# A bag-of-items network: the first layer with the weights held still and the hits streamed

## The chip, the cores and the metric

The kernel runs on all 8 cores of one Trainium2 chip. Each core takes 256 of the 2048 rows and computes them alone, with its own copy of the weights read from memory. The metric is the time of one execution in microseconds, that of the slowest core. Before the change it is 53.05 us, the median of three runs from 52.86 to 53.06.

## The reference

Each row of `r_x` holds 100 item numbers from 0 to 5000. They become a row of zeros and ones, 5001 long, in which a number that comes twice still counts once; the last column is dropped; two linear layers without a nonlinearity follow.

```python
bipr = jnp.zeros((b, n + 1), jnp.float32)           # b = 2048, n = 5000
bipr = bipr.at[jnp.arange(b)[:, None], x].set(1.0)
bipr = bipr[:, :-1]
h = bipr @ W1.T + b1                                # W1 is 256 x 5000
return h @ W2.T + b2                                # W2 is 625 x 256
```

Inputs and outputs are fp32.

## The kernel before, in words

A core's 256 rows are two tiles of 128 (`t` = 0, 1). The 5000 items, padded to 5120, are 40 blocks (`KT`) of 128 items; an item stands on one of 128 lanes (partitions) in one of the 40 blocks.

**Hits.** VectorE makes, from the item numbers, small fp8 codes for each row (`make_codes`, L273): in a first part each item's lane, in a second part its block. TensorE multiplies the two parts for one row (`count`, L351) and gets in PSUM, for 128 lanes by 40 blocks, how often each item occurs. Groups of 24 rows fill two PSUM banks; there are three such buffers, and six groups to a tile, twelve in all. ScalarE takes the sign of a group (L192), which turns counts into zeros and ones, and writes it into `hits`, as [lane, tile, block, row].

**W1 in two parts.** W1 comes in 11 chunks (`CUT`: two blocks, then nine chunks of four, then two) over SyncE's DMA queue into 8 slots. ScalarE (for some chunks VectorE, L281) rounds each chunk to the matmul type fp32r (the high part, L186); VectorE subtracts that from the chunk and rounds the rest (the low part, L285, semaphore `low_made`). Both parts lie side by side in `w1_parts`, as [lane, block, part, 256]. SyncE loads the last three chunks when a low part has freed their slot.

**First layer.** `first_layer(t, c)` (L355 to L365) multiplies, for each block of chunk `c`, the hits of tile `t` (stationary, 128 lanes by 128 rows) with both parts of W1 (moving, 512 columns: 256 high, 256 low). 40 such instructions for each tile add up in one PSUM bank `h_ps[:, t]`, the high sum in its left half, the low sum in its right half. The wait for the Signs stands at chunk 0 of each tile: six groups for tile 0, twelve for tile 1.

**From h to the output.** ScalarE copies the high sum out (`copy_high`, L197), VectorE adds the low sum (`add_low`, L293), TensorE transposes the two 128x128 halves (`transposes`, L370), and ScalarE adds b1 while it copies them out of PSUM (`add_b1`, L203). Then `h` is transposed, as the second layer needs it: `second_layer(n)` (L377) multiplies it, fp32, with W2, in five pieces of columns (300, 325, 295, 165, 165; two of tile 0, three of tile 1). VectorE adds b2 (L300), and SyncE stores each piece.

**Order on TensorE**, which is written out by hand (L381 to L406): 14 instructions on a unit matrix to warm up (`keep_warm`, L334; an fp32 one shows as two records), the counts of groups 0 to 7, chunk 0 of tile 0, the counts of groups 8 to 11, then the chunks, tile 0 ahead of tile 1, the transposes of tile 0 within the last chunks of tile 1, the first piece of the second layer, the transposes of tile 1, and the other pieces.

Of the kernel before, what the change touches and what calls it, by code (L numbers as in the profile page):

```python
# [5 lines left out]
P = 128  # L6
# [6 lines left out]
def bag_mlp_kernel(nc: bass.Bass, x_t: bass.AP, w1_lanes: bass.AP, b1: bass.AP, w2_t: bass.AP, b2: bass.AP,  # L13
# [7 lines left out]
    fp32, f32r = mybir.dt.float32, mybir.dt.float32r  # L21
    i32, fp8 = mybir.dt.int32, mybir.dt.float8e4
    ALU = mybir.AluOpType
    ACT = mybir.ActivationFunctionType

    M, ROWS = x_t.shape
    KT, D = w1_lanes.shape[1:]
    C = w2_t.shape[1]
    TILES = ROWS // P
# [3 lines left out]
    CUT = [0, *range(CHUNK // 2, KT, CHUNK), KT]  # L33
    NCH = len(CUT) - 1
    DC = D // P
# [13 lines left out]
    BANK = 512  # L49
    BR = BANK // KT  # L50
    GR = 2 * BR
    GROUPS = -(-P // GR)
# [4 lines left out]
    PIECES = [(t, cuts[i], cuts[i + 1]) for t, cuts in enumerate(CUTS) for i in range(len(cuts) - 1)]  # L57
# [5 lines left out]
    ctx = ExitStack()  # L63
    with ctx:
        def sb(name, shape, dt):
            return ctx.enter_context(nc.sbuf_tensor(name, shape, dt))

        def sem(name):
            return ctx.enter_context(nc.semaphore(name))
# [3 lines left out]
        w1_parts = sb("w1_parts", [P, KT, 2, D], f32r)  # L73
        hits = sb("hits", [P, TILES, KT, P], f32r)
# [8 lines left out]
        w2_sb = sb("w2_sb", [P, DC, C], fp32)  # L83
        b1_sb = sb("b1_sb", [P, DC], fp32)
        b2_sb = sb("b2_sb", [P, C], fp32)
        ident = sb("ident", [P, P], fp32)
        h_sb = sb("h_sb", [P, TILES, D], fp32)
        ht_sb = sb("ht_sb", [P, TILES, DC, P], fp32)
        y_sb = sb("y_sb", [P, TILES, C], fp32)

        counts = ctx.enter_context(nc.psum_tensor("counts", [P, BUFS, 2, BANK], fp32))
        h_ps = ctx.enter_context(nc.psum_tensor("h_ps", [P, TILES, BANK], fp32))

        x_landed = sem("x_landed")
        w_landed = [sem(f"w_landed{c}") for c in range(NCH)]
        w2_landed, b1_landed, b2_landed = sem("w2_landed"), sem("b1_landed"), sem("b2_landed")
# [5 lines left out]
        signed = sem("signed")  # L102
        high_act, high_dve = sem("high_act"), sem("high_dve")
        low_made = sem("low_made")
        first_done = sem("first_done")
        high_copied = sem("high_copied")
        h_ready = sem("h_ready")
        ht_done = sem("ht_done")
        ht_ready = sem("ht_ready")
        y_done = sem("y_done")  # L110
        y_ready = sem("y_ready")
        stored = sem("stored")
# [8 lines left out]
        def high_of(c):  # L121
            return w1_parts[:, CUT[c]:CUT[c + 1], 0, :]
# [4 lines left out]
        def wait_high(eng, c):  # L127

            if c in HIGH_DVE:
                eng.wait_ge(high_dve, HIGH_DVE.index(c) + 1)  # L130
            else:
                eng.wait_ge(high_act, HIGH_ACT.index(c) + 1)
# [12 lines left out]
            return src, dst  # L145


        def ht_bank(t, c):
            return counts[:, 2 * t, c, 0:P]

        def y_bank(n):

            t, first, last = PIECES[n]
            bank = [counts[:, 1, 0, :], counts[:, 1, 1, :], counts[:, 0, 0, :], counts[:, 0, 1, :], h_ps[:, 0, :]][n]
            return bank[:, 0:last - first]

        @block.sync
# [24 lines left out]
        @block.scalar  # L182
        def _(act):
            def split_high(c):
                act.wait_ge(w_landed[c], 16)
                nc.scalar.activation(high_of(c), landed_of(c), ACT.Copy).then_inc(high_act, 1)  # L186

            def sign(n):

                act.wait_ge(counted, n + 1)  # L190
                src, dst = group_of(n)
                nc.scalar.activation(dst, src, ACT.Sign).then_inc(signed, 1)  # L192

            def copy_high(t):

                act.wait_ge(first_done, t + 1)
                nc.scalar.activation(h_sb[:, t, :], h_ps[:, t, 0:D], ACT.Copy).then_inc(high_copied, 1)  # L197

            def add_b1(t):
                act.wait_ge(b1_landed, 16)  # L200
                for c in range(DC):
                    act.wait_ge(ht_done, DC * t + c + 1)
                    nc.scalar.activation(ht_sb[:, t, c, :], ht_bank(t, c), ACT.Identity,  # L203
                                         bias=b1_sb[:, c:c + 1]).then_inc(ht_ready, 1)

            split_high(0)
            for n in range(GROUPS):
                sign(n)
            split_high(1)
            for n in range(GROUPS, 2 * GROUPS):  # L210
                sign(n)
            for c in HIGH_ACT[2:]:
                split_high(c)
            copy_high(0)
            add_b1(0)
            copy_high(1)
            add_b1(1)

        @block.vector
        def _(dve):  # L220
# [64 lines left out]
                nc.vector.tensor_tensor(low_of(c), landed_of(c), high_of(c).bitcast(fp32),  # L285
                                        ALU.subtract).then_inc(low_made, 1)

            def add_low(t):

                dve.wait_ge(high_copied, t + 1)  # L290
                for c in range(DC):
                    half = h_sb[:, t, c * P:(c + 1) * P]
                    nc.vector.tensor_tensor(half, h_ps[:, t, D + c * P:D + (c + 1) * P], half,  # L293
                                            ALU.add).then_inc(h_ready, 1)

            def add_b2(n):
                t, first, last = PIECES[n]
# [23 lines left out]
            split_high(4)  # L321
            for c in range(3, NCH):
                split_low(c)
            add_low(0)
            add_low(1)
            for n in range(len(PIECES)):
                add_b2(n)

        @block.tensor
        def _(pe):  # L330
            def keep_warm(n):

                for _ in range(n):
                    nc.tensor.matmul(h_ps[:, 1, 0:P], ident[:, :], ident[:, :], start=True, stop=True)  # L334


            WARM = [0, 0, 0, 0, 0, 0, 0, 0, 0, 0, 0, 0]
            LAST = NCH - 3

            def count(n):  # L340
                t, g = divmod(n, GROUPS)

                end = min((g + 1) * GR, P)
                pe.wait_ge(coded, len(CODED[0]) * t + 1 + sum(r1 < end for _, r1 in CODED[t]))
                if n >= BUFS:

                    pe.wait_ge(signed, n - BUFS + 1)
                for r in range(end - g * GR):
                    row, at = g * GR + r, r % BR * KT
                    slices = codes8[0:M, row, P:4 * WORDS].rearrange("m (j n) -> m j n", j=SLICE_PLANES)  # L350
                    last = nc.tensor.matmul(counts[:, n % BUFS, r // BR, at:at + KT], codes8[0:M, row, 0:P],  # L351
                                            slices[:, :, 0:4 * TOPS], start=True, stop=True)
                last.then_inc(counted, 1)

            def first_layer(t, c):  # L355
                pe.wait_ge(low_made, c + 1)
                if c == 0:

                    pe.wait_ge(signed, (t + 1) * GROUPS)
                for k in range(CUT[c], CUT[c + 1]):  # L360
                    last = nc.tensor.matmul(h_ps[:, t, :], hits[:, t, k, :],  # L361
                                            w1_parts[:, k, :, :].rearrange("p a d -> p (a d)"),
                                            start=(k == 0), stop=(k == KT - 1))
                if c == NCH - 1:
                    last.then_inc(first_done, 1)  # L365

            def transposes(t):
                for c in range(DC):
                    pe.wait_ge(h_ready, DC * t + c + 1)
                    nc.tensor.transpose(ht_bank(t, c), h_sb[:, t, c * P:(c + 1) * P], ident[:, :]).then_inc(ht_done, 1)  # L370

            def second_layer(n):
                t, first, last = PIECES[n]
                pe.wait_ge(w2_landed, 16)
                pe.wait_ge(ht_ready, DC * (t + 1))
                for c in range(DC):
                    mm = nc.tensor.matmul(y_bank(n), ht_sb[:, t, c, :], w2_sb[:, c, first:last],  # L377
                                          start=(c == 0), stop=(c == DC - 1))
                mm.then_inc(y_done, 1)

            pe.wait_ge(ident_made, 2)  # L381
            keep_warm(14)
            for n in range(GROUPS + 2):
                count(n)
                keep_warm(WARM[n])
            first_layer(0, 0)
            for n in range(GROUPS + 2, 2 * GROUPS):
                count(n)
                keep_warm(WARM[n])
            first_layer(0, 1)  # L390
            first_layer(1, 0)
            first_layer(1, 1)
            for c in range(2, LAST):
                first_layer(0, c)
                first_layer(1, c)
            for c in range(LAST, NCH):
                first_layer(0, c)
            first_layer(1, LAST)
            first_layer(1, LAST + 1)
            transposes(0)  # L400
            for c in range(LAST + 2, NCH):
                first_layer(1, c)
            second_layer(0)
            transposes(1)
            for n in range(1, len(PIECES)):
                second_layer(n)  # L406


# [28 lines left out]
```

## Time and profile before

| | |
|---|---|
| median of three runs | 53.05 us |
| profiled execution | 52.65 us |
| its span on the slowest core (core 1), first to last instruction | 50.9 us |
| spans of the eight cores | 49.8 to 50.9 us |
| TensorE busy (matmuls) | 39.1 us, 77% |
| VectorE busy | 31.0 us, 61% |
| ScalarE busy | 20.8 us, 41% |
| DMA | 7.00 MB, mean 138 GB/s |

PE is TensorE's stream of matmuls, PEld its weight loads, which run beside the matmuls; DVE is VectorE, ACT is ScalarE. The page cuts the span into 40 slices of 1.27 us and gives each engine's busy share in tenths, and in the row PEclk the clock granted to TensorE in tenths of full speed. A matmul's record reaches past the start of the next one, since matmuls are pipelined: the time that one takes from the next is the distance of their starts, called a step here.

In the lists of work in order of time (the chain of waits and the timelines) a row has its start, its length, the engine with line and operation, the tiles written and read, and how many instructions are merged (x); in brackets stands the idle time ahead of it and what ended it. A line's own list gives shortest, median and longest duration in ns and the first and last start. In the list of stretches each engine's busy time in the stretch is followed by the number of its instructions; then come the granted clock (1.00 is full), the DMA share and GB/s.

### The profile page before, as it was taken

To read this page: it belongs to the slowest core of one execution; us is meant where nothing else is said; L and a number is where in the kernel's file an instruction comes from. 1 tells how busy PE (TensorE), PEld (TensorE's weight loads), DVE (VectorE), ACT (ScalarE), POOL (GpSimd) and SP (SyncE) were. 2 spreads that over 40 slices of the span, in tenths; PEclk is the share of its full clock that TensorE was granted. 3 is DMA by queue.
4 is the path that set the end of the run, shared out by engine and by line. 5 is a ranking of instruction groups with operands and counts; after the bars stand their busy time and mean duration, and the time that the engine had idled before them with its cause. 6 is when DMAs were issued, how large, how long until landed. Compare 5 with 4: busy or idle time off the path is not lost.

```text
span 50.9 us, 967 instructions; the slowest of 8 cores (49.8 to 50.9 us)
## 1 busy us (share of the span) xinstructions
PE 39.1 (77%) x388; PEld 32.9 (65%) x388; DVE 31.0 (61%) x85; ACT 20.8 (41%) x28; POOL 0.7 (1%) x6
## 2 busy tenths in 40 slices
PE   0899971819206958999999999999999997998000
PEld 0899962719106908997777888888888856677000
DVE  0059999999999999980899999900000303336200
ACT  4504025585990850999999920000000333400000
POOL 4100000000000000000000000000000000000000
PEclk9999999997555555555589999999999999999995
DMA  0399699999999781487998400000000000033610
GB/s 0 103 235 225 90 248 312 287 306 306 287 319 325 216 300 45 61 296 181 220 309 224 92 4 0 13 0 0 0 0 0 0 0 0 0 121 131 206 46 0
DMA packets 2978, 7.00 MB, mean 138 GB/s; under 512 B 442, under 2 KB 1182, under 8 KB 2974
## 3 DMA queue, kind: packets, MB, share of 16 engines
q1 hardware_dynamic: 2974, 6.95, 48.1%
q8 instruction: 3, 0.05, 0.3%
q14 instruction: 1, 0.01, 0.0%
HBM read 6.31 MB, written 0.64 MB: 137 GB/s over the span
## 4 chain that ended last, share of the span: by engine, by line
PE 53%; DVE 32%; DMA 4%; issue 1%; ACT 1%; DVEq 0%; ACTq 0%
PE h_ps L361 38%; DVE codes L273 20%; PE counts L377 8%; PE counts L351 6%; DMA x_sb<-x_t 4%; DVE planes L258 4%; DVE place L250 2%; ACT ht_sb L203 1%; DVE index L233 1%; DVE twice L239 1%; PE h_ps L377 1%; DVE w_parts L285 1%; PE counts L370 1%; DVE y_sb L300 1%; DVE wrap L232 1%
## 5 line engine op out<-in xcount | busy, mean ns | idle before, releaser
L361 PE MATMUL h_ps<-w_parts,hits 128*128 128x512 f32 x80 | 21.2, 426 | 0.0
L361 PEld LDWEIGHTS h_ps<-w_parts,hits 128*128 128x128 f32 x80 | 16.3, 208 | 3.4
L351 PE MATMUL counts<-codes 100*128 100x40 fp8e4 x256 | 8.5, 193 | 6.1 <-DVE codes L273 6.1
L192 ACT ACTIVATE hits<-counts 128x960 fp32r<-128x960 f32 (+1 forms) x12 | 9.8, 883 | 7.7 <-PE counts L351 7.7
L285 DVE TENSOR_TENSOR w_parts<-w_raw,w_parts 128x1024 fp32r<-128x1024 f32 (+1 forms) x11 | 11.8, 1122 | 1.6 <-ACT w_parts L186 1.6
L351 PEld LDWEIGHTS counts<-codes 100*128 100x128 fp8e4 x256 | 8.1, 105 | 7.1 <-DVE codes L273 7.1
L273 DVE TENSOR_SCALAR codes<-planes 100x288 int32<-100x288 int32 (+7 forms) x40 | 10.4, 394 | 0.1
L186 ACT ACTIVATE w_parts<-w_raw 128x1024 fp32r<-128x1024 f32 (+1 forms) x9 | 8.0, 976 | 2.2 <-DMA w_raw<-w_lanes 2.2
L293 DVE TENSOR_TENSOR h_sb<-h_ps,h_sb 128x128 f32<-128x128 f32 x4 | 1.0, 285 | 9.0 <-ACT h_sb L197 9.0
L334 PE MATMUL h_ps<-ident 128*128 128x128 f32 x28 | 5.2, 367 | 1.5 <-POOL ident L179 1.5
L334 PEld LDWEIGHTS h_ps<-ident 128*128 128x128 f32 x28 | 5.0, 279 | 1.5 <-POOL ident L179 1.5
L197 ACT ACTIVATE h_sb<-h_ps 128x256 f32<-128x256 f32 x2 | 0.8, 384 | 10.0 <-PE h_ps L361 10.0
L377 PE MATMUL counts<-w_sb,ht_sb 128*128 128x300 f32 (+3 forms) x16 | 4.1, 397 | 0.3 <-ACT ht_sb L203 0.3
L377 PEld LDWEIGHTS counts<-w_sb,ht_sb 128*128 128x128 f32 x16 | 2.8, 189 | 1.4 <-issue 0.7
L300 DVE TENSOR_TENSOR y_sb<-counts,b_sb 128x300 f32<-128x300 f32 (+3 forms) x4 | 1.8, 442 | 2.1 <-PE counts L377 2.0
L203 ACT ACTIVATE ht_sb<-counts,b_sb 128x128 f32<-128x128 f32 x4 | 1.3, 364 | 2.9 <-PE counts L370 2.9
L258 DVE TENSOR_TENSOR planes<-one,place 100x144 int32<-100x144 int32 (+3 forms) x4 | 2.2, 548 | 0.1
L232 DVE TENSOR_SCALAR wrap<-x_sb 100x128 int32<-100x128 int32 x2 | 0.4, 216 | 2.2 <-DMA x_sb<-x_t 2.2
L186 ACT ACT_TABLE_LOAD x1 | 1.3, 1283 | 0.7 <-PEq L430 0.7
L281 DVE CAST w_parts<-w_raw 128x1024 fp32r<-128x1024 f32 x2 | 1.4, 686 | 0.0
L250 DVE TENSOR_SCALAR place<-place 100x128 int32<-100x128 int32 x6 | 1.0, 220 | 0.0
L370 PE MATMUL counts<-ident,h_sb 128*128 128x128 f32 x4 | 0.8, 272 | 0.0
(16 smaller groups left out, 5.7 us busy)
## 6 DMA issues: line engine op xcount, KB each, us to landing
w_raw<-w_lanes SPq DMA_DIRECT2D x9, 512.0 KB, 10.3
w_sb<-w_t SPq DMA_DIRECT2D x1, 625.0 KB, 5.5
w_raw<-w_lanes SPq DMA_DIRECT2D x2, 256.0 KB, 3.2
b_sb<-b SPq DMA_DIRECT2D x1, 312.5 KB, 6.4
y<-y_sb SPq DMA_DIRECT2D x2, 82.5 KB, 3.1
y<-y_sb SPq DMA_DIRECT2D x1, 162.5 KB, 2.1
y<-y_sb SPq DMA_DIRECT2D x1, 150.0 KB, 1.8
y<-y_sb SPq DMA_DIRECT2D x1, 147.5 KB, 2.6
```

Source lines behind the costliest of these rows:

```text
L186: nc.scalar.activation(high_of(c), landed_of(c), ACT.Copy).then_inc(high_act, 1)
L192: nc.scalar.activation(dst, src, ACT.Sign).then_inc(signed, 1)
L203: nc.scalar.activation(ht_sb[:, t, c, :], ht_bank(t, c), ACT.Identity, bias=b1_sb[:, c:c + 1]).then_inc(ht_ready, 1)
L250: step(nc.vector.tensor_scalar(place[0:M, j, :], place[0:M, 0, :], 32 * j, None, ALU.bitwise_xor))
L258: n = step(nc.vector.tensor_tensor(planes[0:M, :, r0:r1], one[0:M, :].unsqueeze(2).broadcast_to([M, PLANES, r1 - r0]), place[0:M, :, r0:r1 ...
L273: last = nc.vector.tensor_scalar(codes[0:M, r0:r1, :].rearrange("m r (j b) -> m b j r", b=BITS)[:, b, 0:used, :], planes[0:M, 0:used, r0:r ...
L285: nc.vector.tensor_tensor(low_of(c), landed_of(c), high_of(c).bitcast(fp32), ALU.subtract).then_inc(low_made, 1)
L300: nc.vector.tensor_tensor(y_sb[:, t, first:last], y_bank(n), b2_sb[:, first:last], ALU.add).then_inc(y_ready, 1)
L334: nc.tensor.matmul(h_ps[:, 1, 0:P], ident[:, :], ident[:, :], start=True, stop=True)
L351: last = nc.tensor.matmul(counts[:, n % BUFS, r // BR, at:at + KT], codes8[0:M, row, 0:P], slices[:, :, 0:4 * TOPS], start=True, stop=True)
L361: last = nc.tensor.matmul(h_ps[:, t, :], hits[:, t, k, :], w1_parts[:, k, :, :].rearrange("p a d -> p (a d)"), start=(k == 0), stop=(k == ...
L377: mm = nc.tensor.matmul(y_bank(n), ht_sb[:, t, c, :], w2_sb[:, c, first:last], start=(c == 0), stop=(c == DC - 1))
```

## The change

The operands of the first layer trade places. The stationary operand is now a 128x128 block of one part of W1 (one half of the 256 outputs), the moving one the hits of all 256 rows. High and low part go into the same accumulator, `ht_ps[:, half]`, 256 columns wide, and what comes out is `h` transposed, 128 of its 256 columns on the partitions. `transposes`, `copy_high` and `add_low` are gone; `add_b1` reads the accumulator, on ScalarE for half 0 and on VectorE for half 1. TensorE waits for all twelve Signs ahead of the first layer, which no longer begins between the counts. In the last chunk half 0 is finished ahead of half 1. The second layer starts with half 0 of the first two pieces. The last piece's PSUM bank is another one.

```diff
-        h_sb = sb("h_sb", [P, TILES, D], fp32)
-        ht_sb = sb("ht_sb", [P, TILES, DC, P], fp32)
+        ht_sb = sb("ht_sb", [P, DC, ROWS], fp32)
...
-        h_ps = ctx.enter_context(nc.psum_tensor("h_ps", [P, TILES, BANK], fp32))
+        ht_ps = ctx.enter_context(nc.psum_tensor("ht_ps", [P, DC, BANK], fp32))
...
-            def copy_high(t):
-                act.wait_ge(first_done, t + 1)
-                nc.scalar.activation(h_sb[:, t, :], h_ps[:, t, 0:D], ACT.Copy).then_inc(high_copied, 1)
-            def add_b1(t):
+            def add_b1():
                 act.wait_ge(b1_landed, 16)
-                for c in range(DC):
-                    act.wait_ge(ht_done, DC * t + c + 1)
-                    nc.scalar.activation(ht_sb[:, t, c, :], ht_bank(t, c), ACT.Identity,
-                                         bias=b1_sb[:, c:c + 1]).then_inc(ht_ready, 1)
+                act.wait_ge(first_done, 1)
+                nc.scalar.activation(ht_sb[:, 0, :], ht_ps[:, 0, 0:ROWS], ACT.Identity,
+                                     bias=b1_sb[:, 0:1]).then_inc(ht_act, 1)
...
-            def add_low(t):
-                dve.wait_ge(high_copied, t + 1)
-                for c in range(DC):
-                    half = h_sb[:, t, c * P:(c + 1) * P]
-                    nc.vector.tensor_tensor(half, h_ps[:, t, D + c * P:D + (c + 1) * P], half,
-                                            ALU.add).then_inc(h_ready, 1)
+            def add_b1():
+                dve.wait_ge(b1_landed, 16)
+                dve.wait_ge(first_done, 2)
+                nc.vector.tensor_scalar(ht_sb[:, 1, :], ht_ps[:, 1, 0:ROWS], b1_sb[:, 1:2], None,
+                                        ALU.add).then_inc(ht_dve, 1)
...
-            def first_layer(t, c):
+            def half_layer(c, part, half):
+                for k in range(CUT[c], CUT[c + 1]):
+                    last = nc.tensor.matmul(ht_ps[:, half, 0:ROWS], w1_parts[:, k, part, half * P:(half + 1) * P],
+                                            hits[:, :, k, :], start=(k == 0 and part == 0),
+                                            stop=(k == KT - 1 and part == 1))
+                return last
+            def first_layer(c):
+                wait_high(pe, c)
+                half_layer(c, 0, 0)
+                half_layer(c, 0, 1)
                 pe.wait_ge(low_made, c + 1)
-                if c == 0:
-                    pe.wait_ge(signed, (t + 1) * GROUPS)
-                for k in range(CUT[c], CUT[c + 1]):
-                    last = nc.tensor.matmul(h_ps[:, t, :], hits[:, t, k, :],
-                                            w1_parts[:, k, :, :].rearrange("p a d -> p (a d)"),
-                                            start=(k == 0), stop=(k == KT - 1))
-                if c == NCH - 1:
-                    last.then_inc(first_done, 1)
-            def transposes(t):
-                for c in range(DC):
-                    pe.wait_ge(h_ready, DC * t + c + 1)
-                    nc.tensor.transpose(ht_bank(t, c), h_sb[:, t, c * P:(c + 1) * P], ident[:, :]).then_inc(ht_done, 1)
+                half_layer(c, 1, 0)
+                half_layer(c, 1, 1)
+            def last_of_first_layer(c):
+                pe.wait_ge(low_made, c + 1)
+                half_layer(c, 0, 0)
+                half_layer(c, 1, 0).then_inc(first_done, 1)
+                half_layer(c, 0, 1)
+                half_layer(c, 1, 1).then_inc(first_done, 1)
...
             for n in range(GROUPS + 2):
                 count(n)
                 keep_warm(WARM[n])
-            first_layer(0, 0)
             for n in range(GROUPS + 2, 2 * GROUPS):
                 count(n)
                 keep_warm(WARM[n])
...
+            pe.wait_ge(signed, 2 * GROUPS)
+            for c in range(NCH - 1):
+                first_layer(c)
+            last_of_first_layer(NCH - 1)
+            pe.wait_ge(w2_landed, 16)
+            pe.wait_ge(ht_act, 1)
+            second_layer(0, 0)
+            second_layer(1, 0)
+            pe.wait_ge(ht_dve, 1)
+            second_layer(0, 1).then_inc(y_done, 1)
+            second_layer(1, 1).then_inc(y_done, 1)
+            for n in range(2, len(PIECES)):
+                second_layer(n, 0)
+                second_layer(n, 1).then_inc(y_done, 1)
```

## Rows read from the trace of the kernel before

**Rows 1.** The page's 40 slices: TensorE's busy tenths and its granted clock.
```profile
PE   0899971819206958999999999999999997998000
...
PEclk9999999997555555555589999999999999999995
```

**Rows 2.** Chain of waits, core 1, from the last counts on: start, length, what.
```profile
19.28 2.85 PE counts L351 x80
22.13 19.13 PE h_ps L361 x76
...
42.11 0.14 issue
42.24 1.25 PE counts L377 x4
...
46.36 0.57 PE h_ps L377 x4
...
47.03 0.33 DVE y_sb L300
```

**Rows 3.** First layer's line alone, core 1, in two stretches: ns shortest/median/longest, starts.
```profile
L361 PE MATMUL h_ps<-w_parts,hits x7: 628/628/775, 22.0 to 24.7; 128*128 128x512 f32 x7
...
L361 PE MATMUL h_ps<-w_parts,hits x47: 389/389/389, 28.4 to 38.8; 128*128 128x512 f32 x47
```

**Rows 4.** Stretches with engines' busy time and granted clock: core 1, core 3, core 0.
```profile
core 1: us, PE busy (x) PEld busy (x) DVE busy (x) ACT busy (x) POOL busy (x), PEclk, DMA share, GB/s
...
25.50:26.50 1.00, 1.00 (x5) 0.84 (x4) 1.00 (x2) 1.00 (x2) 0.00 (x0) 0.87 0.97 320
...
23.50:24.50 1.00, 1.00 (x6) 0.83 (x5) 0.14 (x1) 1.00 (x2) 0.00 (x0) 0.96 0.77 212
...
23.50:24.50 1.00, 1.00 (x4) 0.81 (x3) 0.24 (x1) 1.00 (x2) 0.00 (x0) 0.54 0.91 225
```

**Rows 5.** Timeline of TensorE: last start from idle, core 1, then core 3.
```profile
19.28 2.85 PE L351 MATMUL counts<-codes 100*128 100x40 fp8e4 x80 [0.76 <-DVE codes L273]
...
19.34 2.85 PE L351 MATMUL counts<-codes 100*128 100x40 fp8e4 x80 [0.72 <-DVE codes L273]
```

**Rows 6.** Spans of cores and their mean granted clock.
```profile
core 1: 50.9 us, clock 0.854
...
core 3: 49.8 us, clock 0.897
```

**Rows 7.** The warm-up's line alone, core 1, at full clock, with its weight loads.
```profile
L334 PE MATMUL h_ps<-ident x9: 275/275/275, 5.5 to 6.4; 128*128 128x128 f32 x9
L334 PEld LDWEIGHTS h_ps<-ident x8: 192/192/192, 5.5 to 6.3; 128*128 128x128 f32 x8
```

**Rows 8.** Timeline of TensorE, core 1: first layer's parts and the first transposes.
```profile
17.32 1.20 PE L361 MATMUL h_ps<-w_parts,hits 128*128 128x512 f32 x2
...
21.96 19.30 PE L361 MATMUL h_ps<-w_parts,hits 128*128 128x512 f32 x76
41.10 0.38 PE L370 MATMUL counts<-ident,h_sb 128*128 128x128 f32 x2
41.24 0.71 PE L361 MATMUL h_ps<-w_parts,hits 128*128 128x512 f32 x2
```

**Rows 9.** Timeline of ScalarE, core 1: the last four Signs.
```profile
20.30 3.02 ACT L192 ACTIVATE hits<-counts 128x960 fp32r<-128x960 f32 x4 [1.75 <-PE counts L351]
```

**Rows 10.** The low parts' line alone, core 1, from 15 us on.
```profile
L285 DVE TENSOR_TENSOR w_parts<-w_raw,w_parts x11: 677/1218/1228, 15.5 to 32.3; 128x1024 fp32r<-128x1024 f32 x9, 128x512 fp32r<-128x512 f32 x2
```

**Rows 11.** Groups by line and shape: busy us, mean ns, idle before.
```profile
L293 DVE TENSOR_TENSOR h_sb<-h_ps,h_sb 128x128 f32<-128x128 f32 x4 | 1.0, 285 | 9.0 <-ACT h_sb L197 9.0
L197 ACT ACTIVATE h_sb<-h_ps 128x256 f32<-128x256 f32 x2 | 0.8, 384 | 10.0 <-PE h_ps L361 10.0
...
L300 DVE TENSOR_TENSOR y_sb<-counts,b_sb 128x300 f32<-128x300 f32 x1 | 0.5, 471 | 0.7 <-PE counts L377 0.7
```

More of the change, by code:

```diff
@@ L105, in bag_mlp_kernel @@
         first_done = sem("first_done")
[L106 to L109, printed above, removed]
+        ht_act, ht_dve = sem("ht_act"), sem("ht_dve")
         y_done = sem("y_done")
@@ L145, in group_of @@
             return src, dst
-        def ht_bank(t, c):
-            return counts[:, 2 * t, c, 0:P]
         def y_bank(n):
             t, first, last = PIECES[n]
-            bank = [counts[:, 1, 0, :], counts[:, 1, 1, :], counts[:, 0, 0, :], counts[:, 0, 1, :], h_ps[:, 0, :]][n]
+            bank = [counts[:, 1, 0, :], counts[:, 1, 1, :], counts[:, 0, 0, :], counts[:, 0, 1, :], counts[:, 2, 0, :]][n]
             return bank[:, 0:last - first]
@@ L213, in _ @@
                 split_high(c)
[L214 to L217, printed above, removed]
+            add_b1()
         @block.vector
@@ L323, in _ @@
                 split_low(c)
-            add_low(0)
-            add_low(1)
+            add_b1()
             for n in range(len(PIECES)):
@@ L333, in keep_warm @@
                 for _ in range(n):
-                    nc.tensor.matmul(h_ps[:, 1, 0:P], ident[:, :], ident[:, :], start=True, stop=True)
+                    nc.tensor.matmul(ht_ps[:, 1, 0:P], ident[:, :], ident[:, :], start=True, stop=True)
             WARM = [0, 0, 0, 0, 0, 0, 0, 0, 0, 0, 0, 0]
-            LAST = NCH - 3
             def count(n):
@@ L367, in transposes @@
-            def transposes(t):
-                for c in range(DC):
-                    pe.wait_ge(h_ready, DC * t + c + 1)
-                    nc.tensor.transpose(ht_bank(t, c), h_sb[:, t, c * P:(c + 1) * P], ident[:, :]).then_inc(ht_done, 1)
-            def second_layer(n):
-                t, first, last = PIECES[n]
[L374 to L379, printed above, removed]
+            def half_layer(c, part, half):
[4 more added lines that the diff above has]
+                return last
@@ L381, in _, with second_layer @@
+            def second_layer(n, c):
+                t, first, last = PIECES[n]
+                return nc.tensor.matmul(y_bank(n), ht_sb[:, c, t * P:(t + 1) * P], w2_sb[:, c, first:last],
+                                        start=(c == 0), stop=(c == DC - 1))
             pe.wait_ge(ident_made, 2)
@@ L389, in _ @@
                 keep_warm(WARM[n])
[L390 to L406, printed above, removed]
+            pe.wait_ge(signed, 2 * GROUPS)
[12 more added lines that the diff above has]
+                second_layer(n, 1).then_inc(y_done, 1)
 def kernel(r_x, L0_rec_W1, L0_rec_b1, L0_rec_W2, L0_rec_b2):
```

## The prediction, made before the changed kernel was run

> **What bounds the kernel now.** I read the page first, then the chain of waits, then TensorE's timeline, then the granted clock by stretches on several cores. The page [rows 1]: TensorE is at 9 tenths from about 19 us on, and PEclk falls to 5 in the slices from 13 to 25 us. The chain [rows 2]: VectorE's index work ends at 19.2; from there it is all TensorE, 2.85 us of counts, 19.13 us of first layer, and then the tail. So whatever the first layer takes on TensorE is the time, and its price has two levels [rows 3]: its instructions last 628 ns up to 24.7 us and 389 ns from 28.4 us. Steps, from the first and last start: seven run from 22.0 to 24.7, the first of them 775 - 628 = 147 ns longer (nothing streamed ahead of it), which leaves (2.7 - 0.15) / 6 = 0.427 us a step at half clock (512 columns at 1.2 GHz; the rounded starts allow 0.41 to 0.44); 47 run from 28.4 to 38.8, 10.4 / 46 = 0.2267 us at full clock. That is 13 ns more than 512 columns at 2.4 GHz (213).
>
> When the clock rises therefore matters. In the slice of 25.50 to 26.50 core 1 has a mean of 0.87, so it rose 0.74 us before the slice's end, at 25.76; by the same reckoning core 3 rose at 23.58 and core 0 at 24.42 [rows 4]. TensorE's last start from idle is at 19.28 on core 1 and 19.34 on core 3 [rows 5], and from there it never pauses: the rise came 4.2 us (core 3), about 5.1 (core 0) and 6.5 us (core 1) into unbroken work. Core 1, the last of these to rise, has the longest span [rows 6].
>
> **The change part by part.**
>
> *Amount of streaming.* Before: 80 instructions of 512 columns. After: 40 blocks x 2 halves x 2 parts = 160 of 256 columns, the same 40,960 columns, but twice as many weight loads.
> At half clock a step of 256 columns is 0.427 / 2 = 0.213 us. At full clock the trace has no such operation, so I bound it. Below: the fp32 warm-up instructions of 128 columns, which also hold the array for about 107 ns and have a weight load each, step at 0.9 / 8 = 0.11 us (5.5 to 6.4); their 192 ns loads run hidden beside the streams [rows 7]. Above: the 13 ns of excess falls on each instruction rather than on each column, 107 + 13 = 120 ns. Between: the excess goes by column, 0.2267 / 2 = 0.1133 us. I take 0.1133, as it is the same operation's row, and keep 0.111 and 0.120.
> The Trainium skill (TensorE: Matmul & The Clock Gate, Step-by-step: what each phase is for) says that the array has separate read ports for weights and for the moving operand, so that loading the next weights takes no bandwidth from the running matmul. By that rule the added loads cost nothing and 0.1133 stands; were it wrong, 0.120 and the second rival's 56.1 us; no row here decides it.
>
> *Start of the first layer.* Before, t=0 needs only the hits of rows 0 to 127, so TensorE does two blocks at 17.32 in the middle of the counts and goes on at 21.96, straight behind the counts [rows 8]. After, every instruction streams the hits of all 256 rows, and a wait for all twelve Sign operations stands ahead of the first one. Behind that wait in TensorE's queue lies everything else, so nothing fills it. ScalarE's last four Signs run from 20.30 to 23.32 [rows 9]; they follow the counts, which follow VectorE's codes, and none of that is touched. With 0.14 us from ScalarE's end to TensorE's start, as at 42.11 [rows 2], the first layer starts at 23.46; with the 0.15 us of a start from idle its stream runs from 23.61. TensorE idles from 22.1 to 23.5, and the two blocks that lay in VectorE's shadow at 17.3 are on the path.
>
> *The clock.* The unbroken work that lifts the clock now begins at 23.46, not at 19.28. With the lags above the rise falls between 23.46 + 4.2 = 27.7 and 23.46 + 6.5 = 30.0. The slowest core sets the time, so I take the middle of core 0's and core 1's lags, 5.8 us: 29.2.
>
> *First layer summed.* Half clock from 23.61 to 29.2: 5.59 / 0.2133 = 26.2 instructions. The other 133.8 x 0.1133 = 15.16 us. The stream ends at 44.36; the record ends 0.16 us later (389 - 227), at 44.52. Before, its last record ends at 41.24 + 0.71 = 41.95 [rows 8]. So +2.57 us. In this lies a saving: the transposes of t=0, which cost 0.23 us inside the stream: 0.14 from 41.10 to 41.24, and 0.09 that the two instructions behind them last longer than 0.227 + 0.389 [rows 8].
>
> *The waits on W1.* The low parts are made by VectorE in the same order; the last is made at about 33 us [rows 10], while the last chunk is now wanted eight instructions ahead of the end, at about 43.5. The chunk ahead of it keeps the same lead, as VectorE makes one in 1.2 us and TensorE uses 16 instructions, 1.8 us, on it. SP's queue waits for the same low parts; no DMA moves. Nothing.
>
> *The tail.* Before, from the first layer's end (41.95) to second layer's start (42.24) pass 0.29 us, and from there to TensorE's end (46.93) 4.69 us, of which 0.22 are the second pair of transposes: 4.98 us [rows 2, 8]. After, half 0 is finished four instructions ahead of the end, 0.45 us. ScalarE then starts 0.04 later and needs 0.38 for 128x256 from PSUM [rows 11], TensorE 0.14 more: the second layer starts 0.11 us after the first layer's end. Half 1's bias on VectorE, nearest rows 0.29 for 128x128 and 0.47 for 128x300 [rows 11], so about 0.45, is ready 0.5 us after the end, and is wanted 1.05 us into the second layer (two pieces of half 0 first): hidden, and only if it took over 1.1 us would it show. The second layer keeps its columns and its order of pieces but loses the transposes: 4.47. Together 4.58, a gain of 0.40. The copies, the four adds and the four bias operations that go away were either hidden beside the stream or are in those 0.29 us. What is late next is the last bias add, from 47.03 before [rows 2], and the store behind it, both unchanged; piece 0's store comes some 0.6 us later relative to the end, 2.6 us ahead of it, and has time.
>
> *Sum.* +2.57 - 0.40 = +2.17 us. The profiled execution took 52.65 us (its span of 50.9 and 1.75 around it), so 54.82; it lies 0.40 under the median of the runs shown (53.05), so I forecast 55.2. The unknowns: the rise at 27.7 or 30.0 gives 54.5 or 55.6 (0.47 us per us of delay), a step of 0.111 takes 0.3 off, one of 0.120 adds 0.9.
>
> **The rivals.**
> 1. *The clock rises as before.* If a pause of 1.4 us does not set the lag back, core 1 rises at 25.76: 10.1 instructions at half clock, 149.9 x 0.1133 = 16.98, stream end 42.74, TensorE's end 47.48, +0.55: 53.6. For it: the counts and first layer together are one stretch of heavy work. Against it: from the seventh slice on the PE row goes up and down between 0 and 9, and in that part PEclk falls and stays at 5 [rows 1]. The Trainium skill (same page, Why this matters for your kernels) warns only of idle gaps longer than this one, and would side with this rival; that is a rule for keeping a clock already granted, and no row here shows a rise across such a pause.
> 2. *Each instruction pays the 13 ns.* Step 0.120, +0.90: 56.1. For it: the weight loads double, and the excess is absent at half clock, so it need not be a rate of columns. Against: the fp32 instructions with a load each show 5 ns at most over their 107 [rows 7].
> 3. *The other side: an early rise.* The kernel is not slower if the slowest core's clock rises by 24.57: there the stream ends at 42.19, and the shorter tail makes up for the lost 1.4 us. At core 3's 23.58 the whole first layer runs at full speed, 160 x 0.1133 = 18.1 us, and the time is 52.6. For it: the lags of the cores differ by 2.3 us, and core 3 rose that early. Against: it needs all eight cores, only 1.1 us after the restart.
> 4. *The weight loads come out from cover.* If a load of 256-column steps could not run beside the stream, each adds up to 0.11 us, up to 134 x 0.11 = 15 us: 58 to 70. Against: rows 7, where they do run beside streams of that length.
>
> **How the numbers follow.** The forecast, a late rise with a step near 0.113, has 0.54 (alone 54.5 to 55.7); rival 2, with the same late rise, 0.28; rival 1 0.08; rival 3 0.05; rival 4 and the like 0.05. The range from 53.5 to 56.5 leaves out rivals 3 and 4 and the edges of the others. A difference under 0.5% (0.27 us) can't be told from none: faster by more than that, 0.04, most of rival 3; within it 0.03, the rest of it and the lower edge of rival 1; slower 0.93.
>
> **What would show it.** TensorE idle from about 22.1 to 23.5 with the Signs as releaser; PEclk at 5 until 27.7 to 30.0 instead of 23.6 to 25.8; 26 or so instructions of 256 columns at 0.213, then steps of 0.113 (0.120 is rival 2); weight loads never the releaser; TensorE's second layer starting 0.1 us after the first layer's end and 4.5 us long. Clock rises at the old places would prove me wrong by 1.6 us, and steps over 0.125 the other way.

## The result, and the profile after

The changed kernel takes 56.41 us, the median of four runs from 55.91 to 56.67, against 52.95 us for the kernel before beside it (four runs): 1.063 times as long, 95% interval 1.053 to 1.074. The profiled execution took 56.30 us with a span of 54.5 on core 1, where 52.65 and 50.9 stood before. All ratios here are of the chip's faster runs alone, while this profiled execution was one of the slower, in which cores 0 to 3 have longer spans (median 54.1 us) than cores 4 to 7 (53.5).

The page's 40 slices, which answer to [rows 1]:

```profile
PE   0899996374048089289999999999999989991000
...
PEclk9999999999555555555599999999999999999855
```

TensorE's row has a new hole, the 2 in the slice that begins at 21.8 us, just ahead of the first layer. The chain of waits from the last counts on [rows 2]:

```profile
19.26 0.99 PE counts L331 x24
...
20.28 3.04 ACT hits L185 x4
...
23.36 20.78 PE ht_ps L338 x156
...
44.22 0.48 ACT ht_sb L190
44.71 0.14 issue
44.84 4.47 PE counts L361 x20
...
49.41 0.33 DVE y_sb L282
```

Four Signs of ScalarE now stand in the chain, between counts and first layer. Before, TensorE passed from one to the other without a stop. The first layer's line in two stretches of core 1 [rows 3], and its weight loads (duration shortest/median/longest in ns, first and last start):

```profile
L338 PE MATMUL ht_ps<-hits,w_parts x17: 415/415/583, 23.4 to 26.9; 128*128 128x256 f32 x17
...
L338 PE MATMUL ht_ps<-hits,w_parts x132: 283/283/283, 28.1 to 43.8; 128*128 128x256 f32 x132
L338 PEld LDWEIGHTS ht_ps<-hits,w_parts x132: 192/192/192, 28.1 to 43.8; 128*128 128x128 f32 x132
```

At full clock 132 instructions start within 15.7 us: 15.7 / 131 = 0.120 us a step. At half clock, (3.5 - 0.17) / 16 = 0.21, where 0.17 is what the first instruction lasts longer than the others. The clock rose in these slices, the first line core 1's, the second core 7's [rows 4]:

```profile
27.00:28.00 1.00, 1.00 (x9) 1.00 (x8) 1.00 (x2) 1.00 (x3) 0.00 (x0) 0.79 0.84 308
...
26.00:27.00 1.00, 1.00 (x9) 1.00 (x8) 1.00 (x2) 1.00 (x3) 0.00 (x0) 0.74 1.00 288
```

That is 27.42 on core 1 (0.58 us at full clock) and 26.52 on core 7; the other cores lie between, or up to 27.5. Last, the stores: when SyncE issues the five, then by size and with the median time from issue to landing; the pieces leave in the order 150.0, 162.5, 147.5, 82.5 and 82.5 KB. First the kernel before, core 1, with what SyncE waited for at the very end:

```profile
44.10 3.62 SPq L172 DMA_DIRECT2D y<-y_sb  x5
...
y<-y_sb SPq DMA_DIRECT2D x2, 82.5 KB, 3.1
y<-y_sb SPq DMA_DIRECT2D x1, 162.5 KB, 2.1
y<-y_sb SPq DMA_DIRECT2D x1, 150.0 KB, 1.8
y<-y_sb SPq DMA_DIRECT2D x1, 147.5 KB, 2.6
...
SPq L64 <- DMA y<-y_sb: 2.8, 1, 2.8
```

The same of the changed kernel, core 1:

```profile
47.24 2.85 SPq L165 DMA_DIRECT2D y<-y_sb  x5
...
y<-y_sb SPq DMA_DIRECT2D x2, 82.5 KB, 4.3
y<-y_sb SPq DMA_DIRECT2D x1, 162.5 KB, 3.5
y<-y_sb SPq DMA_DIRECT2D x1, 150.0 KB, 2.3
y<-y_sb SPq DMA_DIRECT2D x1, 147.5 KB, 3.4
...
SPq L64 <- DMA y<-y_sb: 4.0, 1, 4.0
```

TensorE's last record ends at 49.30, 2.4 us later than before (46.93); the span ends 3.6 us later. The other 1.3 us lie behind TensorE, in the stores: each takes longer to land. The change moves one of them. Piece 0's store leaves 2.06 us ahead of TensorE's end instead of 2.83; the others leave as before. Core 1 is among the cores where this shows most. Core 5 of the same execution:

```profile
y<-y_sb SPq DMA_DIRECT2D x2, 82.5 KB, 3.1
y<-y_sb SPq DMA_DIRECT2D x1, 162.5 KB, 2.6
```

From TensorE's end to the span's end it is 4.7 to 5.3 us on cores 0 to 3 (3.6 to 3.9 before), and 4.0 to 4.6 on cores 4 to 7 (4.0 to 4.3 before): on average 1.2 us more on the first four, 0.2 on the others. The 1.3 us of core 1 are the upper end of what the stores cost in this execution.

### The profile page after: what moved, and what is told of

It reads as the page before. It is cut to its first block, busy times and chain, and to the rows that moved or that the text cites. A ratio compares the mean times of both kernels' runs of the same rounds, so it can differ in the third digit from the quotient of the medians.

```text
span 54.5 us, 1106 instructions; the slowest of 8 cores (52.9 to 54.5 us)
## 1 busy us (share of the span) xinstructions
PE 39.8 (73%) x464; PEld 38.0 (70%) x464; DVE 30.5 (56%) x82; ACT 19.4 (35%) x23; POOL 0.7 (1%) x6
## 4 chain that ended last, share of the span: by engine, by line
PE 48%; DVE 30%; ACT 6%; DMA 4%; issue 1%; DVEq 0%; ACTq 0%
PE ht_ps L338 38%; DVE codes L257 19%; PE counts L361 8%; ACT hits L185 6%; DMA x_sb<-x_t 4%; DVE planes L242 4%; PE counts L331 2%; DVE place L234 1%; DVE index L217 1%; DVE twice L223 1%; DVE w_parts L269 1%; ACT ht_sb L190 1%; DVE y_sb L282 1%; DVE wrap L216 1%; DVE place L237 1%
## 5 line engine op out<-in xcount | busy, mean ns | idle before, releaser
L338 PE MATMUL ht_ps<-hits,w_parts 128*128 128x256 f32 x160 | 21.2, 299 | 1.2 <-ACT hits L185 1.2
L338 PEld LDWEIGHTS ht_ps<-hits,w_parts 128*128 128x128 f32 x160 | 21.0, 208 | 1.4 <-ACT hits L185 1.4
L275 DVE TENSOR_SCALAR ht_sb<-ht_ps,b_sb 128x256 f32<-128x256 f32 x1 | 0.5, 484 | 11.8 <-PE ht_ps L338 11.8
L315 PE MATMUL ht_ps<-ident 128*128 128x128 f32 x28 | 6.0, 408 | 1.5 <-POOL ident L172 1.5
L315 PEld LDWEIGHTS ht_ps<-ident 128*128 128x128 f32 x28 | 5.8, 319 | 1.5 <-POOL ident L172 1.5
L361 PE MATMUL counts<-w_sb,ht_sb 128*128 128x165 f32 (+3 forms) x20 | 4.5, 378 | 0.2 <-ACT ht_sb L190 0.2
L361 PEld LDWEIGHTS counts<-w_sb,ht_sb 128*128 128x128 f32 x20 | 3.4, 190 | 1.2 <-issue 0.4
L282 DVE TENSOR_TENSOR y_sb<-counts,b_sb 128x165 f32<-128x165 f32 (+3 forms) x5 | 2.1, 419 | 2.5 <-PE counts L361 2.3
L217 DVE SCALAR_TENSOR_TENSOR index<-x_sb,wrap 100x128 int32<-100x128 int32 x2 | 0.6, 292 | 0.1
L223 DVE SCALAR_TENSOR_TENSOR twice<-index 100x128 int32<-100x128 int32 x2 | 0.6, 292 | 0.1
## 6 DMA issues: line engine op xcount, KB each, us to landing
y<-y_sb SPq DMA_DIRECT2D x2, 82.5 KB, 4.3
y<-y_sb SPq DMA_DIRECT2D x1, 162.5 KB, 3.5
y<-y_sb SPq DMA_DIRECT2D x1, 147.5 KB, 3.4
```

The lines of the kernel that those rows point to most:

```text
L282: nc.vector.tensor_tensor(y_sb[:, t, first:last], y_bank(n), b2_sb[:, first:last], ALU.add).then_inc(y_ready, 1)
L315: nc.tensor.matmul(ht_ps[:, 1, 0:P], ident[:, :], ident[:, :], start=True, stop=True)
L338: last = nc.tensor.matmul(ht_ps[:, half, 0:ROWS], w1_parts[:, k, part, half * P:(half + 1) * P], hits[:, :, k, :], start=(k == 0 and part ...
L361: return nc.tensor.matmul(y_bank(n), ht_sb[:, c, t * P:(t + 1) * P], w2_sb[:, c, first:last], start=(c == 0), stop=(c == DC - 1))
```

## The experiments

Theory A says that each fp32r instruction with its weight load pays some 13 ns at full clock; theory C, that the wait for all Signs puts back the rise of the clock; theory E, that the second layer's new order sends the first two stores close together. Their rivals are in the expectations. They ran in three groups, each on one chip with the kernel before beside it (the times in brackets are its medians): before_split, before_bunch, after_order and after_fill (before: 52.6 us); step_table, before_fill, before_fill_order and after_fill_order (52.4); the other three (52.4).

**before_split**: twice as many instructions, the old roles of the operands.

```diff
-                    last = nc.tensor.matmul(h_ps[:, t, :], hits[:, t, k, :],
-                                            w1_parts[:, k, :, :].rearrange("p a d -> p (a d)"),
+                    for part in range(2):
+                        last = nc.tensor.matmul(h_ps[:, t, part * D:(part + 1) * D], hits[:, t, k, :],
+                                                w1_parts[:, k, part, :],
```

> The kernel before, with each 512-column instruction of the first layer cut into two of 256 columns (high, low) on the same stationary block of hits; nothing else changes. Theory A (each instruction with its weight load pays some 13 ns at full clock, whichever operand is which): steps of 0.120 us, a pair 0.240 instead of 0.2267; some 69 pairs at full clock, first layer about 0.9 us longer, time about 53.9 us (ratio 1.017). Rival B (the 0.120 comes from the changed kernel's moving operand, two runs of 128 hits, or from its stationary operand out of W1): steps of 0.113, time unchanged within 0.3 us.

53.95 us, ratio 1.027 (1.020 to 1.035). The first layer's line on core 0 at full clock:

```profile
L362 PE MATMUL h_ps<-w_parts,hits x115: 283/283/283, 27.8 to 41.5; 128*128 128x256 f32 x115
```

13.7 / 114 = 0.120 us. Theory A holds: the cost comes with the count of instructions, whichever operand stands still, and rival B falls. The time rose by more than the 0.9 us worked out; the lower end of the interval, 2.0%, is 1.05 us. TensorE's last record ends at 47.4 us on the average of the eight cores, against 46.4 in the kernel before: 1.0 us.

**step_table**: the steps by themselves, in one stretch at full clock. The changed chunks (`c`) no longer add up to the first layer, so the kernel's time is not used; `...` stands for further arguments.

```diff
+                    if c in (4, 5):    # m = 64 or 32 stationary columns
+                        last = nc.tensor.matmul(ht_ps[0:m, half, 0:ROWS], w[:, 0:m], hits[:, :, k, :], ...)
+                    if c in (6, 7):    # m = 128 or 64 moving columns
+                        last = nc.tensor.matmul(ht_ps[:, half, 0:m], w, hits[:, 0, k, 0:m], ...)
+                    if c == 8:         # as before the change, 512 columns
+                        last = nc.tensor.matmul(counts[:, 0, 0, :], hits[:, half, k, :], ...)
+                    if c == 9:         # hits stationary, 256 columns
+                        last = nc.tensor.matmul(counts[:, 0, 0, 0:D], hits[:, half, k, :], w1_parts[:, k, part, :], ...)
```

> The changed kernel with other operations in six chunks of the first layer, all at full clock, to measure a step by itself (these chunks' share of the result is left out or wrong in shape): chunk 3 as in the changed kernel, chunk 4 a stationary block of 64 columns, chunk 5 of 32 columns (moving 256); chunk 6 a stationary block of 128 columns with 128 moving, chunk 7 with 64 moving; chunk 8 hits stationary with 512 columns of W1 moving, chunk 9 with 256. Theory A1 (a fixed 13.3 ns for each instruction): 0.120 us in chunks 3, 4, 5 and 9, 0.2267 in 8, 0.067 in chunk 6 unless a load of 128 columns can't be hidden behind it. Theory A2 (13.3 ns are a part of the weight load that is not hidden, in proportion to its columns): 0.120 in 3 and 9, 0.113 in chunk 4, 0.110 in chunk 5. In chunks 6 and 7 the load of 128 columns bounds the step: by the warm-up's step some 0.11 us in both, against 0.067 and 0.04 if loads are free.

TensorE's timeline on core 6; the third row is from the timeline of a later stretch, and its first record is the last with 64 columns:

```profile
29.84 2.80 PE L354 MATMUL ht_ps<-hits,w_parts 128*128 128x256 f32 x22
32.47 3.80 PE L341 MATMUL ht_ps<-hits,w_parts 128*64 128x256 f32 x32
...
34.18 1.98 PE L341 MATMUL ht_ps<-hits,w_parts 128*64 128x256 f32 x16
...
36.11 3.66 PE L345 MATMUL ht_ps<-hits,w_parts 128*128 128x128 f32 x32
39.60 3.90 PE L348 MATMUL counts<-w_parts,hits 128*128 128x512 f32 x16
```

The distance between the starts of two groups, over the number of steps: 128 stationary columns 2.63 / 22 = 0.120 us; 64 columns 1.71 / 15 = 0.114; 32 columns 1.93 / 17 = 0.114. With 128 or 64 moving columns 3.49 / 32 = 0.109, though such streams would hold the array for only 53 or 27 ns at 2.4 GHz: there the load of 128 columns sets the pace. So a load runs beside a stream, but not at no cost. Of the 13 ns about half goes when the stationary block is halved, as theory A2 says; the rest stays with 32 columns, where A2 wanted 0.110. The mechanism of the remaining 7 ns stays open.

**after_fill**: the changed kernel without its pause.

```diff
+            keep_warm(3)
             pe.wait_ge(signed, 2 * GROUPS)
```

> The changed kernel with three warm-up instructions (six records of 0.213 us at half clock, 1.3 us) between the last counts and the wait for the Signs, so that TensorE does not pause between 21.9 and 23.4 us. Theory C (the pause puts back the rise of the clock): the rise comes at 23.5 to 25.8 us as in the kernel before instead of 26.5 to 27.5 in the profiled run of the changed one, some 2 us earlier, 0.44 us gained for each, time about 55.5 us. Rival D (the pause does not matter, the rise depends on the first layer's work alone): rise and time as in the changed kernel.

54.84 us, ratio 1.038 (1.029 to 1.047) against 1.063 for the changed kernel. The earliest and the latest rise, on core 3 and on core 6 in the same columns as [rows 4]:

```profile
22.00:23.00 1.00, 1.00 (x9) 1.00 (x6) 0.69 (x2) 1.00 (x3) 0.00 (x0) 0.65 0.81 266
...
25.00:26.00 1.00, 1.00 (x9) 1.00 (x9) 1.00 (x2) 1.00 (x3) 0.00 (x0) 0.85 0.81 255
```

22.70 and 25.30, where the changed kernel had 26.5 to 27.5. The added instructions write nothing that is used; they only keep TensorE busy. Theory C holds and rival D falls.

**after_order**: the pieces of the second layer one after another.

```diff
             second_layer(0, 0)
-            second_layer(1, 0)
             pe.wait_ge(ht_dve, 1)
             second_layer(0, 1).then_inc(y_done, 1)
-            second_layer(1, 1).then_inc(y_done, 1)
-            for n in range(2, len(PIECES)):
+            for n in range(1, len(PIECES)):
```

> The changed kernel with the second layer's pieces one after another (half 0, half 1 of piece 0, then of piece 1): the first store leaves about 0.5 to 0.7 us earlier. Theory E (stores close together): the last store lands 0.5 to 0.7 us earlier behind TensorE's end, time down from 56.4 to about 55.8. Rival F: the time stays within 0.3 us of the changed kernel. If VectorE's bias of half 1 came too late, TensorE would stall in front of piece 0's half 1; I expect no stall (ready 0.35 us after the start of the second layer, wanted 0.58 after it).

55.98 us, ratio 1.067 (1.058 to 1.075): by the time, no difference. The trace says why the time can't tell it here. The slowest core's stores land sooner, as theory E has it, though the second not as soon as before the change (2.1):

```profile
y<-y_sb SPq DMA_DIRECT2D x2, 82.5 KB, 3.1
y<-y_sb SPq DMA_DIRECT2D x1, 162.5 KB, 2.9
...
SPq L64 <- DMA y<-y_sb: 2.8, 1, 2.8
```

From TensorE's end to the span's end it is 3.6 to 4.1 us over the eight cores, against 4.0 to 5.3 in the changed kernel, and TensorE does not stall in the second layer. But the clock rose later in this execution, between 26.7 us and, on core 3, 29.5:

```profile
29.00:30.00 1.00, 1.00 (x8) 1.00 (x8) 1.00 (x1) 0.54 (x2) 0.00 (x0) 0.75 0.44 173
```

Where the rise falls differs from core to core and from execution to execution, and that spread is as large as the effect sought. The next kernels therefore take it out.

**before_bunch**: close stores in the kernel before.

```diff
-                dve.wait_ge(y_done, n + 1)
+                dve.wait_ge(y_done, max(n + 1, 2))
```

> The kernel before, in which the bias add of the first output piece waits for the second piece too, so that the first two stores leave about 0.6 us apart instead of 1.34; nothing else changes. Theory E (the end of the changed kernel is longer because its first two stores leave close together and the later ones land behind them): TensorE's end to span's end grows from 3.6 to 4.3 us on the cores to 4.0 to 5.3 us, landing of the second store from about 2.1 to 3.4 us, time up by 0.5 to 1.2 us. Rival F (it is longer for another reason, as that the cores end closer together): unchanged within 0.3 us.

53.46 us, ratio 1.016 (1.006 to 1.026). The second store (162.5 KB) lands 4.0 us after its issue on the slowest core, and from TensorE's end to the span's end it is 4.3 to 4.8 us:

```profile
y<-y_sb SPq DMA_DIRECT2D x2, 82.5 KB, 3.9
y<-y_sb SPq DMA_DIRECT2D x1, 162.5 KB, 4.0
...
SPq L64 <- DMA y<-y_sb: 3.6, 1, 3.6
```

On TensorE nothing moved. Against its end on core 0, the first store leaves 1.3 us later than in the kernel before, the second 0.4 us later, the other three as before; and of these last three each lands later behind TensorE's end. Theory E holds for this kernel, with a price between 0.3 and 1.4 us (the interval).

**after_fill_order**: the changed kernel with all pauses filled and the pieces in order; **before_fill** and **before_fill_order**: the kernel before with its pauses filled, the second also with tile 0's chunk 2 ahead.

```diff
# after_fill_order, on top of after_order
-            WARM = [0, 0, 0, 0, 0, 0, 0, 0, 0, 0, 0, 0]
+            WARM = [0, 0, 0, 0, 0, 6, 0, 4, 0, 0, 0, 5]
# before_fill
+            WARM = [0, 0, 0, 0, 0, 6, 0, 0, 0, 0, 0, 0]
             first_layer(0, 0)
+            keep_warm(2)
# before_fill_order, in addition
             first_layer(0, 1)
+            first_layer(0, 2)
             first_layer(1, 0)
             first_layer(1, 1)
+            first_layer(1, 2)
-            for c in range(2, LAST):
+            for c in range(3, LAST):
```

> The changed kernel with all of TensorE's pauses filled by warm-up instructions (behind the counts of group 5, of group 7 and of group 11) and the output pieces one after another: clock full from before 20 us, first layer from 23.4 in 160 steps of 0.120, 19.2 us, to 42.7; TensorE's end near 47.1, last store 3.9 us later, time about 52.9. Against before_fill_order it then shows what the turned first layer costs with the clock taken out: 13.3 ns x 70 to 80 more instructions (0.9 to 1.1 us) and the work that lay in the wait for the Signs (some 2.0 us), less the shorter tail (0.6): about 2.4 us.

> The kernel before with warm-up instructions in TensorE's two long pauses: six (2.6 us at half clock) behind the counts of tile 0, where it idles from 12.8 to 15.7, and two (0.85 us) behind the first chunk of tile 0, where it idles from 18.3 to 19.2. Theory C (the rise of the clock follows the start of unbroken work): the clock rises before 20 us or never falls, the first layer runs at full clock; tile 0's chunk 1 is done by 22.2, then TensorE waits for the Signs until 23.4, and 74 blocks of 0.2267 end at 40.4 instead of 41.8 on the slowest core: about 1.4 us less, near 51.3. Rival D (only the first layer's own instructions lift the clock): rise at 23.6 to 25.8 as before, time unchanged.

> The same, and in addition tile 0's chunk 2 ahead of tile 1's chunk 0, so that TensorE has work while the last Signs run. Theory C: another 0.9 us of streaming moves into the wait, first layer's end near 39.5, time about 50.4. If chunk 3's low part (made at 25.5 in the kernel before) is now late, TensorE stalls at chunk 3 for some tenths. Rival D: as before_fill, no change.

before_fill 51.76 us, ratio 0.987 (0.980 to 0.993); before_fill_order 51.19, ratio 0.974 (0.969 to 0.980); after_fill_order 53.37, ratio 1.016 (1.010 to 1.021). All three sit 0.5 to 0.8 us above what was worked out. One reason is that the fills did not hold the clock on every core: in before_fill_order core 5 fell again at 21.5 and rose at 24.9, and core 5 is the slowest. On core 0 of before_fill_order and of after_fill_order the first layer ran at full clock from 21.5 us on. before_fill_order:

```profile
17.27 1.20 PE L361 MATMUL h_ps<-w_parts,hits 128*128 128x512 f32 x2
...
21.50 17.56 PE L361 MATMUL h_ps<-w_parts,hits 128*128 128x512 f32 x76
```

after_fill_order:

```profile
23.27 19.46 PE L338 MATMUL ht_ps<-hits,w_parts 128*128 128x256 f32 x160 [0.40 <-ACT hits L185]
```

The times differ by 2.2 us (53.37 - 51.19, on one chip), but each kernel's slowest core still had a stretch at half clock. On core 0, at equal clock, TensorE ends 2.7 us later in the turned kernel (47.44 against 44.72). before_fill_order also moves chunk 2 into a pause; against before_fill, which does not, the times differ by 1.6 us. The 160 steps of 0.120 take 19.2 us, where 80 of 0.2267 take 18.1; and they start at 23.3, behind the last Sign, where the other kernel goes on at 21.5 with two blocks already done.

**after_fill_all** with **after_fill_order_2**: the order of the pieces once more, the clock held in both.

```diff
# after_fill_all, on top of the changed kernel
+            WARM = [0, 0, 0, 0, 0, 6, 0, 4, 0, 0, 0, 5]
```

> The changed kernel with all three pauses of TensorE filled, but its own order of output pieces (half 0 of two pieces first). Beside it on the same chip runs the same kernel with the pieces one after another, so that the clock is out of the comparison. Theory E (close stores): TensorE's end to span's end 4.0 to 5.3 us against 3.6 to 4.0, the time 0.4 to 0.8 us above the other. Rival F (the order of pieces does nothing for the time): within 0.2 us of it.

> The kernel of after_fill_order once more, as the partner of after_fill_all on the same chip: about 53.4 us; theory E puts it 0.4 to 0.8 us below its partner, rival F within 0.2 us.

54.02 us, ratio 1.036 (1.028 to 1.045), against 53.61, ratio 1.028 (1.021 to 1.035). The intervals of the ratios overlap, but the two ran side by side, six times each: their means differ by 0.43 us (worked out from the twelve times: 0.2 to 0.7), at the lower edge of theory E. So the order costs some 0.4 us. By what way is less clear: in this execution the changed order's distance from TensorE's end to the span's end was 3.5 to 4.4 us, not 4.0 to 5.3, on average only 0.15 us above its partner's. What else lengthened the stores by 1.2 us on cores 0 to 3 in the first profile is not settled. That the cores end close together, rival F's example, does not do it alone: in after_fill_order TensorE ends within 0.2 us on seven cores, and their distance is 3.6 to 4.0 us.

**before_fill_more**: longer fills, on top of before_fill_order.

```diff
-            WARM = [0, 0, 0, 0, 0, 6, 0, 0, 0, 0, 0, 0]
+            WARM = [3, 0, 4, 0, 0, 9, 0, 0, 0, 0, 0, 0]
             first_layer(0, 0)
-            keep_warm(2)
+            keep_warm(4)
```

> before_fill_order with more warm-up instructions (three behind the counts of group 0, four behind group 2, nine behind group 5, four behind the first chunk of tile 0), to keep the clock from falling again on the cores where it did (core 5 fell at 21.5 us and rose at 24.9). Theory C: no core falls between 20 and 25 us, the slowest core loses 1.6 us of first layer at most, time 50.4 to 51.0. If the longer fills are still running at half clock when the codes are ready, the counts come late and the time is above 51.2.

50.71 us, ratio 0.974 (0.966 to 0.981): faster than the kernel before on the same chip by 1.0 to 1.8 us. before_fill_order, on another chip, had the same ratio, so a gain of the longer fills over it is not shown in the time. The slices of its slowest core:

```profile
PE   0799998897993993999999999999999979995000
...
PEclk9999999999999999999999999999999999999965
```

The clock no longer falls before TensorE is done, on this core or any other. TensorE does more work in total and the kernel ends earlier.

## Why the prediction was right, and where it was not

The forecast of slower, by 2.2 us, held in its sign and in two causes, the wait for the Signs and the later rise of the clock. The time came out 1.2 us above it, near the upper end of the range, and that it stayed inside is partly luck: two errors below cancel. Step by step, on core 1:

- *Start of the first layer*: 23.46 forecast, 23.36 measured; ScalarE's Signs are the releaser, as forecast. Right.
- *The rise of the clock*: forecast 29.2, within 27.7 to 30.0. This execution had 27.42, and 26.5 to 27.5 over the eight cores, all ahead of the range; another of the same first layer (after_order) had 26.7 to 29.5. The cause was right, as after_fill shows. The central value was too late for this execution: 1.78 us x 0.44 (one less 0.120 / 0.2133) = 0.8 us too much. The shortest lag was also mis-sized: 3.2 us on core 7 (23.31 to 26.52) against the 4.2 that I had read off core 3.
- *The step at full clock*: I took 0.1133 and measured 0.120, so rival 2 came true: 133.8 x 0.0067 = 0.9 us too little. The reading of the 13 ns as a rate of columns was the mistake. Rows 7 had been put against rival 2, but they are fp32 and the first layer is fp32r, and the price did not carry over: an fp32 stream of 128 columns, a load with each, steps at 0.112 us by the trace's exact starts, an fp32r stream that holds the array as long at 0.120. Why the two types differ stays open. By the Trainium skill (TensorE: Matmul & The Clock Gate, Step-by-step: what each phase is for), as the prediction read its rule of separate read ports, the doubled loads would have cost nothing; the measured steps (0.120 with 128 stationary columns, 0.114 with 64) show a cost, and they decide.
- These two errors cancel, by chance: the first layer's last record ends at 44.60, forecast 44.52.
- *The start of the second layer*: forecast 0.11 us after that, measured 0.24. ScalarE's bias operation took 0.48 us, not the 0.38 of the Copy that I took as its row. VectorE's took 0.48 and was hidden. The second layer's 4.47 us was met to 0.01.
- *The stores*: this is the term that failed. I wrote that piece 0's store "has time" and put its delay at nothing. The span ended 5.2 us behind TensorE instead of 3.9, 1.3 us more. before_bunch shows that a close first pair of stores makes the later ones land later, after_order shows 3.6 to 4.1 us once they are apart, and after_fill_all against its partner puts the order's price at some 0.4 us. The rest of core 1's 1.3 us stays open; on cores 4 to 7 the whole lengthening was 0.2 us. I had looked at when the bytes leave, and not at how long each store took to land behind the one ahead of it.

Sum for the profiled execution: forecast +2.17; measured +3.65, of which +2.37 up to TensorE's end and +1.3 behind it. Rivals 1 and 3, both with an early rise, did not come: a pause of 1.25 us was enough to put the rise back, by 3.4 us on the average of the eight cores (27.0 against 23.6 in after_fill). Rival 4 did not come either, since loads of 192 ns ran beside steps of 0.120. Rival 2's 56.1 is nearer to the 56.41 than the forecast, but with a rise that was too late and without the stores.

## What to carry to other kernels

Turning a matmul round keeps the columns but not the number of weight loads: a shorter stream behind each load is dearer even where the load seems hidden, so price a new shape by its own step, measured in one stretch with the others. TensorE, whose clock followed its own work here, paid for a wait twice, in the idle time and in the time until its clock came back; useless work in its pauses was the cheapest gain found here, 1.3% in before_fill and 2.6% with chunk 2 moved into a pause as well. And a store belongs to the path until it has landed, so the distance between stores counts, not only the last one's issue.

## What the runs showed of the hardware that I had not expected

A load of 128 fp32r columns, when nothing else limits, paces TensorE at 0.109 us; beside a stream of 256 columns (107 ns) a step is 13 ns longer than the stream, beside 512 columns the same 13, and 7 with 64 or 32 stationary columns. At half clock no excess shows (0.213 a step). The two stores of 82.5 KB took, by their median on the slowest core, between 2.3 (before_fill_order) and 4.3 us (the changed kernel) to land, in kernels that store the same bytes; how closely the stores ahead of them leave is one cause, and not the only one.
